# Four-layer sequence block: output projection bank, sums of squares and order of the first layer's step

### Which function is being tuned?

```python
zxbcdt = einsum('bld,di->bli', hidden_states, W_in)     # 2 x 1024 x 512
gate, xBC, dt = zxbcdt[..., :1024], zxbcdt[..., 1024:2080], zxbcdt[..., 2080:]
xBC = silu(conv_b + sum of four shifted xBC * conv_w)   # causal, per channel
x, Bm, Cm = xBC[..., :1024], xBC[..., 1024:1040], xBC[..., 1040:]
dt = softplus(dt + dt_bias); dA = exp(dt * -exp(A_log)) # 16 heads of 64
def step(h, inp):
    h = h * dA_t + (dt_t * x_t) * B_t
    y = einsum('bhpn,bn->bhp', h, C_t)
y = (y + D_skip * x) * silu(gate)
y = y * rsqrt(mean(y * y) + EPS) * norm_w
out = einsum('bld,do->blo', y, W_out)
x = layernorm(x_in + out)
```

### What does the change do?

The projection of the second chunk goes to bank 6 instead of bank 4, and the sums of squares stand in two columns of bank 5. The sum of squares of the first chunk moves ahead of the fourth x projection, that of the second chunk behind the first gate product. On ScalarE the second chunk's squares move behind the decays, behind the fourth eviction, and the gram eviction moves behind the first SiLU. The layer norm's last operation, for all steps but the last, moves from VectorE to ScalarE as one activation with scale and bias; GpSimd makes the bias. VectorE runs the scan of decays in halves, the second chunk's first half ahead of the token split (`turn`), and updates the state and adds the first chunk's output before it prepares the next step's dt. TensorE transposes dt between the two halves of the next step's first x projection.

```diff
@@ -174,6 +174,8 @@
     ps_f = psum[:, 4]
     ps_y = psum[:, 5:7].rearrange("p r (c t) -> p r c t", c=2 * G)
     ps_m = psum[:, 7]
+    ps_q = ps_y[:, 0, 0, 0:C]
+    ps_o = (ps_m, psum[:, 6])
 
     s_small, s_const, s_prep = sem("small"), sem("const"), sem("prep")
     s_stage = [sem(f"stage{i}") for i in range(4)]
@@ -349,7 +351,9 @@
         def norm(n):
             j = n % C
             pool.wait_ge(s_var, n + 1)
-            inverse_root(pool, order, mv[:, j, 1:2], powers, mv[:, j, 2:3]).then_inc(s_std, 1)
+            order(inverse_root(pool, order, mv[:, j, 1:2], powers, mv[:, j, 2:3]))
+            order(pool.tensor_tensor(mv[:, j, 3:4], mv[:, j, 0:1], powers[:, 3:4], ALU.mult))
+            pool.tensor_tensor(mv[:, j, 3:4], mv[:, j, 3:4], mv[:, j, 2:3], ALU.mult).then_inc(s_std, 1)
 
         def halos(s):
             b, other = s % B, (s + 1) % B
@@ -364,15 +368,15 @@
         for s in range(NS):
             if s:
                 tree(C * s - 2)
+                scale(C * s - 2)
                 tree(C * s - 1)
-                scale(C * s - 2)
-                scale(C * s - 1)
                 norm(C * s - 2)
             else:
                 pool.wait_ge(s_small, 80)
             if s + 1 < NS:
                 halos(s)
             if s:
+                scale(C * s - 1)
                 norm(C * s - 1)
         following_stage["constants"]()
         following_stage["bound"](0)
@@ -491,6 +495,11 @@
                 ins = act.activation(tmp.rearrange("p g (h d) -> p g h d", h=HQ)[:, :, i, :],
                                      ps_m.rearrange("p (g h d) -> p g h d", g=G, h=HQ)[:, :, i, :], ACT.Copy, scale=mask[:, i:i + 1])
             ins.then_inc(s_stm, 1)
+
+        def normalize(n):
+            j = n % C
+            act.wait_ge(s_std, n + 1)
+            act.activation(xr[:, j, :], xr[:, j, :], ACT.Identity, bias=mv[:, j, 3:4], scale=mv[:, j, 2:3]).then_inc(s_done, 1)
 
         high_piece(0)
         turn(0)
@@ -515,14 +524,16 @@
             evict(s, 2)
             if s:
                 high_y(C * s - 1)
-                square(C * s - 1)
             decay(s)
             bc_out(s)
             evict(s, 3)
-            gram(s)
+            if s:
+                square(C * s - 1)
             for q in range(4):
                 silu(s, q)
-                if q:
+                if q == 0:
+                    gram(s)
+                else:
                     tokens(s, q - 1)
             for p in range(4):
                 gate(s, p)
@@ -540,6 +551,9 @@
                 for i in range(NG, NW):
                     high_piece(i)
             own_heads(C * s)
+            if s:
+                normalize(C * s - 2)
+                normalize(C * s - 1)
             if s + 1 < NS:
                 bc(s + 1)
                 exp(s + 1)
@@ -623,7 +637,7 @@
         def mean_sq(n):
             j = n % C
             dve.wait_ge(s_sp, n + 1)
-            dve.tensor_scalar(rs[:, j, 0:1], ps_y[:, j, 0, 0:1], EPS, None, ALU.add).then_inc(s_rv, 1)
+            dve.tensor_scalar(rs[:, j, 0:1], ps_q[:, j:j + 1], EPS, None, ALU.add).then_inc(s_rv, 1)
 
         def residual(n):
             s, j = n // C, n % C
@@ -631,7 +645,7 @@
             dve.wait_ge(s_op, n + 1)
             dve.wait_ge(s_xr[j], 16 * s + 16)
             dve.wait_ge(s_rs, n + 1)
-            dve.scalar_tensor_tensor(out=out, in0=(ps_m, ps_f)[j], scalar=rs[:, j, 1:2], in1=out, op0=ALU.mult, op1=ALU.add).then_inc(s_res, 1)
+            dve.scalar_tensor_tensor(out=out, in0=ps_o[j], scalar=rs[:, j, 1:2], in1=out, op0=ALU.mult, op1=ALU.add).then_inc(s_res, 1)
             dve.wait_ge(s_res, n + 1)
             order(dve.bn_stats(stats[:, j, :], out))
             dve.memset(hold, 0.0)
@@ -673,11 +687,12 @@
             dve.wait_ge(s_exc, 16 * HG * (s + 1))
             dve.tensor_tensor(ex, ex, exc.unsqueeze(1).broadcast_to([P, G, T]), ALU.mult).then_inc(s_ex, 1)
 
-        def scan(n):
+        def scan(n, half):
             s, j = n // C, n % C
-            dve.wait_ge(s_L[j], 16 * s + 16)
-            order(dve.memset(L[j][:, :, 0:1], 0.0))
-            for q in range(Q):
+            if half == 0:
+                dve.wait_ge(s_L[j], 16 * s + 16)
+                order(dve.memset(L[j][:, :, 0:1], 0.0))
+            for q in (2 * half, 2 * half + 1):
                 own = L[j][:, heads(q), :].rearrange("p h t -> p (h t)")
                 scanned[j] = order.mark(dve.tensor_tensor_scan(own, own, ident4.rearrange("p h t -> p (h t)"), 0.0, ALU.mult, ALU.add))
 
@@ -749,22 +764,23 @@
             if s == 0:
                 low_piece(NX + 2)
                 low_piece(NX + 3)
+            else:
+                mean_sq(C * s - 2)
             conv_pair(s, 2)
             if s:
-                mean_sq(C * s - 2)
-                mean_sq(C * s - 1)
                 residual(C * s - 2)
             conv_pair(s, 3)
+            scan(C * s, 0)
             if s:
-                normalize(C * s - 2)
+                mean_sq(C * s - 1)
+            scan(C * s, 1)
+            if s:
                 residual(C * s - 1)
-            scan(C * s)
-            if s:
-                normalize(C * s - 1)
             weigh(C * s)
             mix(C * s, 0)
             mix(C * s, 1)
             cumulate(s)
+            scan(C * s + 1, 0)
             if s + 1 < NS:
                 turn(s + 1)
             else:
@@ -773,15 +789,15 @@
             if s == 0:
                 for i in range(NG, NW):
                     low_piece(i)
-            scan(C * s + 1)
+            scan(C * s + 1, 1)
+            update(C * s)
+            output(C * s, 0)
+            output(C * s, 1)
             if s + 1 < NS:
                 soft(s + 1, 0)
             weigh(C * s + 1)
             mix(C * s + 1, 0)
             mix(C * s + 1, 1)
-            update(C * s)
-            output(C * s, 0)
-            output(C * s, 1)
             if s + 1 < NS:
                 soft(s + 1, 1)
             else:
@@ -829,7 +845,7 @@
 
         def turn_z(s):
             pe.wait_ge(s_bcr, s + 1)
-            wait(pe, s_res, C * (s - 1))
+            wait(pe, s_gs, s)
             for j in range(C):
                 last = pe.transpose(ps_f[:, 256 + j * H:256 + (j + 1) * H], bcr[Z0:Z0 + H, HALO + j * P:HALO + (j + 1) * P],
                                     ident[Z0:Z0 + H, Z0:Z0 + H])
@@ -858,29 +874,32 @@
                 if j == 0:
                     pe.wait_ge(s_stm, n + C)
                 else:
-                    pe.wait_ge(s_gs, min(s + 2, NS))
+                    pe.wait_ge(s_ya, R * (n + 1))
                 if n == 0:
                     pe.wait_ge(s_wlo, NW)
-            last = three((ps_m, ps_f)[j], lambda i, k: y[i][:, k, :], lambda c, k: wo[c][:, k, :], 4 * half, 4 * half + 4, M)
+            last = three(ps_o[j], lambda i, k: y[i][:, k, :], lambda c, k: wo[c][:, k, :], 4 * half, 4 * half + 4, M)
             if half:
                 last.then_inc(s_op, 1)
 
         def sum_sq(n):
             j = n % C
             pe.wait_ge(s_tree, n + 1)
+            wait(pe, s_rv, n)
             pe.wait_ge(s_ya, R * C * (n // C + 1))
-            pe.matmul(ps_y[:, j, 0, 0:1], sg[:, 0, cols(j)], ones, start=True, stop=True).then_inc(s_sp, 1)
-
-        def x_proj(s, p):
+            pe.matmul(ps_q[:, j:j + 1], sg[:, 0, cols(j)], ones, start=True, stop=True).then_inc(s_sp, 1)
+
+        def x_proj(s, p, halves=(0, 1)):
             if s == 0 and p == 0:
                 pe.wait_ge(s_wlo, NX)
             if p < 2:
                 wait(pe, s_sg, 4 * (s - 1) + p + 3)
             else:
                 pe.wait_ge(s_acc, M * s + 2 * p - 2)
-            for m in (2 * p, 2 * p + 1):
-                last = three(ps_r[:, p % 2, m % 2, :], lambda i, k: wx[i][:, k, m * P:(m + 1) * P], lambda c, k: x[c][:, k, :], 0, KD, KD)
-            last.then_inc(s_xp, 1)
+            for half in halves:
+                m = 2 * p + half
+                last = three(ps_r[:, p % 2, half, :], lambda i, k: wx[i][:, k, m * P:(m + 1) * P], lambda c, k: x[c][:, k, :], 0, KD, KD)
+            if half:
+                last.then_inc(s_xp, 1)
 
         def x_turn(s, q):
             pe.wait_ge(s_xs, 4 * s + q + 1)
@@ -926,6 +945,7 @@
             wait(pe, s_su, G * n)
             wait(pe, s_ya, R * n)
             wait(pe, s_rv, C * s)
+            wait(pe, s_res, C * s)
             for i in range(2):
                 for g in range(G):
                     for r in range(R):
@@ -954,11 +974,9 @@
             turn_a(s)
             if s:
                 out_proj(C * s - 2, 1)
+                sum_sq(C * s - 2)
             x_proj(s, 3)
             gram(s)
-            if s:
-                sum_sq(C * s - 2)
-                sum_sq(C * s - 1)
             if s:
                 out_proj(C * s - 1, 0)
             x_turn(s, 0)
@@ -966,6 +984,8 @@
                 out_proj(C * s - 1, 1)
             x_turn(s, 1)
             gate(s, 0)
+            if s:
```

(4 more changed lines are left out.)

### What does the profiler show before the change?

The page is one execution under the profiler, slowest core; times in us unless marked ns, Lnnn a source line. Parts: engine busy times, 40 slices in busy tenths (PEclk is TensorE's granted clock), DMA queues, the critical chain, the costliest instruction groups (busy, mean ns, idle before and its releaser), DMA issues.

```text
span 1123.2 us, 17876 instructions
## 1 busy us (share of the span) xinstructions
PE 1061.2 (94%) x6800; PEld 927.2 (83%) x6800; DVE 733.3 (65%) x1311; ACT 573.0 (51%) x1190; POOL 321.8 (29%) x433
## 2 busy tenths in 40 slices
PE   5789999999999997899999999899999999999997
PEld 5778888888888885788999998888888888888886
DVE  6799989898989988856866687855342233223213
ACT  6857766667668673565665556662302311321320
POOL 1013223140413213334443534313312312321331
PEclk9889999999999998999999999999999999999999
DMA  6504031313213065401011100408012002002001
GB/s 198 194 10 144 32 120 47 102 52 97 91 57 128 2 213 188 174 25 38 1 38 39 39 11 28 142 24 295 1 42 72 0 28 85 1 1 76 1 1 57
DMA packets 41589, 81.20 MB, mean 72 GB/s; under 512 B 7456, under 2 KB 13472, under 8 KB 39456
## 3 DMA queue, kind: packets, MB, share of 16 engines
q1 hardware_dynamic: 41504, 80.06, 20.9%
HBM read 67.19 MB, written 12.85 MB: 71 GB/s over the span
## 4 chain that ended last, share of the span: by engine, by line
PE 61%; DVE 18%; ACT 10%; issue 5%; POOL 3%; DMA 2%; SPq 1%; POOLq 0%; DVEq 0%; ACTq 0%
PE banks L1875 21%; PE banks L821 13%; PE banks L1888 11%; PE banks L1523 8%; PE banks L1491 4%; DVE a_L L682 2%; PE banks L940 2%; DVE c_gx L1382 1%; PE banks L890 1%; PE banks L932 1%; DVE a_ygl L726 1%; ACT L428 1%; ACT L424 1%; DVE c_cv L1358 1%; ACT a_xs L456 1%
## 5 line engine op out<-in xcount | busy, mean ns | idle before, releaser
L1775 ACT ACTIVATE d_sg<-banks,d_gs 128x512 f32<-128x512 f32 x64 | 44.0, 688 | 224.9 <-PE banks L1875 224.9
L1818 DVE SCALAR_TENSOR_TENSOR d_h<-banks,d_us,d_sg 128x512 f32<-128x512 f32 x64 | 48.0, 751 | 163.7 <-PE banks L1875 151.4
L1749 POOL TENSOR_TENSOR d_hl<-d_h,d_hh 128x512 fp32r<-128x512 f32 x64 | 83.3, 1302 | 158.2 <-ACT d_hh L1779 158.1
L1888 PE MATMUL banks<-d_wd,d_hh 128*128 128x512 f32 x256 | 101.1, 395 | 0.0
L1888 PE MATMUL banks<-d_wd,d_hl 128*128 128x512 f32 x256 | 100.9, 394 | 0.0
L340 POOL TENSOR_TENSOR a_sg<-a_sg 128x512 f32<-128x512 f32 x16 | 31.1, 1943 | 223.7 <-ACT a_sg L448 223.7
L658 DVE SCALAR_TENSOR_TENSOR a_xs<-a_xpre,a_cvec,a_xs 128x256 f32<-128x256 f32 x192 | 90.1, 538 | 2.8 <-ACT a_xs L456 2.8
L472 ACT ACTIVATE a_xdt<-banks,a_dt 128x64 f32<-128x64 f32 x256 | 56.6, 349 | 41.2 <-PE banks L890 41.2
L821 PE MATMUL banks<-a_xth,a_wxh 128*128 128x256 f32 x256 | 76.6, 299 | 0.6 <-DVE a_wxl L577 0.6
L821 PE MATMUL banks<-a_xth,a_wgh 128*128 128x256 f32 x256 | 74.9, 293 | 0.0
L821 PE MATMUL banks<-a_xtl,a_wxh 128*128 128x256 f32 x256 | 74.1, 289 | 0.0
(11 more groups left out here) (283 smaller groups left out, 3117.1 us busy)
## 6 DMA issues: line engine op xcount, KB each, us to landing
a_L<-decays SPq DMA_DIRECT2D x16, 1024.0 KB, 5.0
a_xf<-in_x_turned SPq DMA_DIRECT2D x16, 256.0 KB, 3.0
a_xr<-in_x SPq DMA_DIRECT2D x16, 256.0 KB, 2.7
tokens<-a_xr SPq DMA_DIRECT2D x16, 256.0 KB, 4.8
c_xb<-tokens SPq DMA_DIRECT2D x16, 256.0 KB, 3.2
d_xin<-tokens SPq DMA_DIRECT2D x16, 256.0 KB, 4.9
d_r<-tokens SPq DMA_DIRECT2D x16, 256.0 KB, 2.7
d_wd_codes<-in_down_w SPq DMA_DIRECT2D x4, 1024.0 KB, 9.3
```

The lines of the kernel that those rows point to most:

```text
L1749: pool.tensor_tensor(hl[:, m, :], h32[:, m % 2, :], hh[:, m, :].bitcast(F32), ALU.subtract).then_inc(s_hl, 1)
L1775: act.activation(sg[:, m % 2, :], ps_g[:, m % 2, :], ACT.Silu, scale=gs[:, m:m + 1]).then_inc(s_sg, 1)
L1818: dve.scalar_tensor_tensor(out=h32[:, m % 2, :], in0=ps_u[:, m % 2, :], scalar=us[:, m:m + 1], in1=sg[:, m % 2, :], op0=ALU.mult, op1=ALU. ...
L1888: ins = pe.matmul(ps_o[:, c % 2, :], h[:, m, cols(c)], wd[:, m, :], start=(m == 0 and h is hh), stop=(m == M - 1 and h is hl))
```

### How fast was the old version?

| | before |
|---|---|
| time, median of 3 runs | 1123.78 us (1123.45 to 1126.69) |
| profiled execution, its own time | 1124.91 us |
| its span in the trace | 1123.2 us |
| PE busy | 1061.2 us (94%) |
| DVE busy | 733.3 us (65%) |
| ACT busy | 573.0 us (51%) |
| step from 289 to 340 us: PE busy | 48.95 of 51 us |
| the same step: DVE, ACT, POOL busy | 46.92, 34.97, 12.66 us |
| granted clock of six 51 us stretches, 85 to 391 us | 1.00, 0.97, 0.97, 0.97, 0.97, 1.00 |

### Did it help?

Faster: a run takes 1.6% less time than it did.

The changed kernel takes 1107.97 us (median of four executions) beside 1123.76 us of the kernel before: ratio 0.9844, 95% interval 0.9825 to 0.9864. The four took 1104.83, 1106.41, 1109.54 and 2620.71 us; the last, slow for a cause that is not known, counts in the median and not in the ratio, and the other three have the median 1106.41 us. Its profiled execution took 1106.41 us, with a span of 1104.7 us beside 1123.2.

A forecast was written before the change was run, and what follows sets the result against it. TensorE was taken to bound the first layer, busy 48.95 of 51 us a step. Waits 15.9 us plus clock 6 less a new wait 6 gave 16 us, less 1 for reappearing waits: 1109 us, between 1101 and 1118.

The forecast's parts named there:

- TensorE's wait for the gram eviction: First layer's steps: this wait, 4.2 us in total, goes because the second projection no longer shares the gram product's bank.
- The slow clock behind that wait: Stretch behind the gram product, mean clock 0.63, costing 1.5 us in four of six stretches: expected gone, 6 us.
- single-column sums: Sums ahead of the projection behind the gram product: without them and idle time there, the slow clock was expected gone.
- The wait for C: TensorE's wait for the decays and C (line 848), 3.0 us: mostly goes, since ScalarE's 1.04 us square leaves the way.
- The wait for dt's eviction: TensorE's wait at line 834, 2.9 us: covered by the half projection now ahead of it.
- The wait for the first chunk's output: TensorE's wait at line 932, 5.8 us: goes, since VectorE adds that output before the dt work.
- The new wait of the second chunk's state: Behind dt's transpose only half a projection hides VectorE's work: the state waits 0.9 us a step, 6 us in seven.
- The removed VectorE normalization shortens no TensorE work by itself: Layer norm's last operation moved to ScalarE: no TensorE work shortened by itself, and ScalarE has room for it.
- dt work: VectorE's work behind dt's transpose, put at 1.50 us, with about 1.4 us of half projection to hide it.

### Why was the prediction right, and where a step of it missed?

The prediction said 1109 us, between 1101 and 1118, and the time is 1107.97 (ratio to the kernel before 0.9844). The main cause of the gain is the wait that the shared PSUM bank forced on TensorE and the slow clock behind that wait. With the bank move alone the program went from 1125.11 to 1113.15 us on the same chip (ratio 0.9894, interval 0.9859 to 0.9929); in the traces six steps fell from 305.4 to 295.3 us, 10.1 of the 13.8 us that the whole change takes from them. "Six steps" are the second to the seventh of the eight steps of the first layer, in one trace of each kernel.

- TensorE's wait for the gram eviction (ScalarE's read-out of the gram product from the shared bank), sized 4.2 us in seven steps: right. It was 3.6 us in six steps and is gone with the bank move alone.
- The slow clock behind that wait, sized 6 us: right in size, and right that it hangs on the wait. Four of six steps ran about 3 us of the projection at 1.2 GHz (granted clock 0.50 to 0.58), after 2.5 us in which TensorE was busy for 1.39 to 1.53. In those steps it was busy about 1.5 us longer than in the two at the full clock. With the bank move alone all six steps ran at clock 1.00, though the 0.5 us wait for C just ahead stayed, and so did the single-column sums, which the prediction also named as a cause. Why two steps kept the full clock behind the same wait (busy 1.53 and 1.54 of 2.5 us) stays open.
- The wait for C (one input of the gram product, from ScalarE), sized 3.0 us: gone, but it is not shown that ScalarE's new order took it away in the changed kernel. With the squares put back ahead of the decays on ScalarE this wait was 0.3 us in six steps. That kernel was slower, 1113.72 us, and six steps took 5.0 us more, by another road: GpSimd's sum of the squares then ran beside VectorE's convolution, of which six operations took 4.20 us instead of 2.45, and TensorE waited 8.2 us instead of 5.3 for the weighing (VectorE's product of B with the decays). The Trainium skill, SBUF — State Buffer, section "Who interferes with whom", states that a VectorE instruction with two SBUF inputs contends with a GpSimd instruction that reads SBUF; the two lengths of the same convolution agree with it.
- The wait for dt's eviction, sized 2.9 us: right. It is gone, and 2.9 us of it came back in six steps when dt's transpose was put ahead of the whole projection again.
- The wait for the first chunk's output, sized 5.8 us and put down to VectorE's new order: gone, but too large a term. In six steps it was 2.7 us; 3.1 us were a single wait in the eighth step, where TensorE's other waits grew from 2.9 to 6.0 us. VectorE's order did take the wait away, but it is worth little in time. With the update put back behind the mixing the program took 1108.2 us; 0.5 us a step returned at that place and the wait for the weighing shrank from 5.3 to 4.0 us; six steps took 1.4 us more.
- The new wait of the second chunk's state, sized 0.9 us a step, 6 us: measured 0.9 us a step, 5.3 us in six. Its reason was the step that failed. The prediction had VectorE held up by dt's transpose behind half a projection. The trace shows VectorE without idle time from the scan's second half through the dt work to the weighing. The 1.50 us that the prediction counted as dt work is the convolution of B and C, which stands behind it in VectorE's list. With the transpose put back ahead of the whole projection six steps took 291.5 us, as before that edit (291.6): 2.9 us of wait for dt's eviction came back and the wait for the weighing fell to 1.9.
- "The removed VectorE normalization shortens no TensorE work by itself": this missed what it does to TensorE's waits. With it back on VectorE six steps took 296.6 us, 5.0 more, 4.5 of them as longer waits of TensorE for VectorE. The program's times show a smaller difference, ratios of 0.9867 and 0.9844 to the kernel before (some 2.6 us), and their intervals overlap. So by the traces about a third of the steps' gain needs VectorE's relief, although VectorE, 45.3 of 48.6 us busy, was never the fullest engine.

That the sum came so close is in part luck. It counted 4.1 us of waits in the eighth step, of which about 1.0 came off, and it had no term for the start, which was 2.9 us shorter.

The parts do not add up: the bank move alone takes 10.1 us from six steps, and taking the VectorE relief out of the whole change puts 5.0 back. Each is worth more or less according to what else bounds the step. The 4.7 us of the spans' difference outside the six steps were not isolated. Of them 2.9 lie in the start, where the clock differs between executions: from 60 us to the second step's exponential it was 0.83 before and 0.93 after, but 0.84 in the kernel with the transpose put back, which took 1107.19 us.

### What carries over to other kernels?

Where an accumulator shares a PSUM bank with a small product that another engine must read out first, look at the granted clock of the matmuls behind that wait too: here the clock cost more (6 us) than the wait (3.6 us). Here, once the fullest engine's waits were gone, the next engine closed the loop, so work taken off an engine that is over 90% busy can pay though it is not the fullest. A new wait names the instruction that came last, not the reason: look up the releasing engine's own idle time. Where it has none, the engine itself is late, and a new order elsewhere may only move the wait.

### What did the runs show of the hardware?

Behind a stretch with 1.39 to 1.54 us of work in 2.50 us TensorE's clock fell to about half (0.50 to 0.58 over 3 us) in four steps of six and stayed full in two. It stayed full in all six once the projection no longer waited for the gram eviction: in one of these steps gram product and sums then took 1.23 of 1.30 us. Six operations of VectorE's convolution took 2.45 or 4.20 us, by whether GpSimd added beside them, so moving work on ScalarE that only feeds GpSimd changed VectorE's speed.
